# Cross-attention with a quantised feed-forward on 8 cores: one load queue, context product first, normalisation on VectorE, four transpose banks

## The chip, the cores and the metric

The kernel runs on all 8 cores of one Trainium2 chip. Every core executes the same program on its own 512 tokens; nothing is exchanged between cores. The metric is the device time in microseconds of the slowest core. Engines: TensorE (PE) for matmuls and transposes, VectorE (DVE), ScalarE (ACT), GpSimd (POOL), SyncE (SP), which here only issues transfers.

## What is computed

The reference, cut to what matters (batch 2, 2048 tokens of 512 features, 128 context rows per batch, 16 heads of 32):

```python
h = layernorm(x)                                   # mean and variance over the 512 features
Q, K, V = h @ W_Q, ctx @ W_K, ctx @ W_V            # split in 16 heads of 32
s = where(mask, -inf, Q K^T / sqrt(32)); attn = softmax(s)
x = x + (attn V) @ W_O
h = layernorm(x)
xd, wd = mx_quantise(h), mx_quantise(W_F)          # blocks of 32, scaled to a 6-bit grid, scaled back
out = x + xd @ wd.T + bias
```

## The kernel before

Each core takes 512 tokens as four tiles of 128 (TILES = 4, index i) and the 512 features as four chunks of 128 (KC = 4, index c or k). The order of all work is written out by hand, one instruction stream for each engine, and semaphores join them. Float32 products that need precision are made of three float32r products: an operand is split into a rounded part `hi` (a copy on ScalarE) and the rest `lo` (a subtraction, on VectorE for most, on GpSimd for some).

The head, up to the query products, goes like this.

Loads. SP issues the four tiles of x (L273), wq in two halves (L275), wf, wv, wo and the bias (L276 to L279). ScalarE issues the mask, ctx (L459) and wk in two halves (L465) from its own queue.

Mask. VectorE and TensorE build from the mask row the columns `valid`, `mask_bias`, `first` and the matrix `pick` (L607 to L625), which replaces masked context rows. TensorE multiplies ctx with `pick` into the transposed context (L862), ScalarE copies it out as ctxT, and TensorE makes the keys of chunk c from wk and ctxT (L871).

Normalisation of tile i. VectorE: bn_stats (L603), bn_aggr (L594), veps = variance + eps (L598), nmean = - mean (L599). GpSimd: rstd = veps to the power of -1/2 (L309), shift = nmean * rstd (L315). ScalarE: xn = x * rstd + shift (L469). TensorE: four transposes (xT, L821 through the helper) into one of two banks. ScalarE copies them out as xnT hi, VectorE makes xnT lo (L590). xT(2) and xT(3) wait until the bank has been read by xnT_lo(0) and xnT_lo(1).

Queries and maxima. The queries of chunk c are 12 matmuls of 512 columns (L884). They start when xnT lo of all tiles and wq lo of chunk c are there, and stand behind the keys in TensorE's stream. maxima(c, i) (L902) multiplies the queries with keys laid out by head (k_diag, made on GpSimd, L336), and VectorE takes the largest entry of each head (row_max, L665). There are three banks for it: matmul number n waits for row_max number n - 3. max_rows(g) (L910) transposes the maxima of two chunks, once VectorE has eight more of them, and ScalarE negates them (neg_max). The score products begin at L933 when queries_lo(3) is done.

Weight scales. w_scales(i) on VectorE is a block maximum over one quarter of wf (amax, L670), a scale (scl, L676) and its reciprocal (rscl, L682), and waits for wf's transfer. GpSimd divides by them (w_over) and ScalarE rounds to the grid. Groups 0 and 1 stand around queries_lo(0), groups 2 and 3 behind the last row_max.

GpSimd's stream in the head: constants, then the four rstd and shift pairs with two small selections between them, then a memset of row_max (128 x 1024, L341), then k_diag and two quarters of wq lo.

TensorE also runs matmuls whose result nobody reads (keep_warm, L835): one at the start, seven ahead of the first transposes.

## Time and profile before

| | |
|---|---|
| runs shown | 90.28, 90.44, 88.16 us, median 90.28 |
| profiled execution | 88.02 us |
| its span, first to last instruction, slowest core (3) | 86.3 us |
| spans of the eight cores | 84.4 to 86.3 us |
| busy of the span on core 3 | PE 91%, DVE 64%, POOL 54%, ACT 44% |
| chain that ended last | PE 61%, DMA 19%, ACT 6%, DVE 6% |

The span leaves out 1.7 us of the profiled execution's time, which lie before the first and after the last instruction. "Busy" of TensorE includes matmuls that run slowly. A span is that of one core; the slowest of eight counts.

### The profile page before, as it was taken

The page shows a single profiled execution, that of the slowest core. Times are in us where ns is not written, and L with a number is a line of the kernel's source. Part 1 is how long each engine was busy: PE and PEld are TensorE (multiplying, and loading weights), DVE is VectorE, ACT ScalarE, POOL GpSimd, SP SyncE. Part 2 cuts the span into 40 slices and gives each one's busy share as a digit, 9 for nine tenths or more (in the row PEclk, how much of TensorE's full clock was granted, in tenths as well). Part 3 has the DMA queues.
Part 4 walks back from the last instruction along what each step waited for, and adds up shares of the span by engine and source line. Part 5 has one row for each costly group of instructions (what it writes and reads, how often), then busy time and mean ns, then how long its engine had stood idle before and what let it go on. Part 6 is the DMA issues. An engine that isn't in the chain of part 4 may idle for free.

```text
span 86.3 us, 1498 instructions; the slowest of 8 cores (84.4 to 86.3 us)
## 1 busy us (share of the span) xinstructions
PE 78.2 (91%) x558; PEld 58.6 (68%) x558; DVE 55.3 (64%) x121; ACT 38.1 (44%) x59; POOL 47.0 (54%) x73
## 2 busy tenths in 40 slices
PE   0799849799999998999999999999999989999970
PEld 0689739688868773543647655878788768778770
DVE  0153774768999684768762938656499996705840
ACT  2403396763021349746979494200025653450200
POOL 6230652029999708980860824150025789899920
PEclk9999999999999999999999999999999999999999
DMA  0979989999892000000000000000000000001253
GB/s 5 223 145 345 244 255 327 294 317 368 279 296 72 0 0 0 0 0 0 11 0 0 0 11 0 0 0 0 0 8 0 0 0 0 0 0 52 107 224 103
DMA packets 5289, 7.96 MB, mean 92 GB/s; under 512 B 290, under 2 KB 2594, under 8 KB 5282
## 3 DMA queue, kind: packets, MB, share of 16 engines
q1 hardware_dynamic: 4080, 6.55, 23.9%
q10 hardware_dynamic: 1202, 1.31, 6.0%
q8 instruction: 4, 0.07, 0.4%
q14 instruction: 3, 0.02, 0.1%
HBM read 6.82 MB, written 1.05 MB: 91 GB/s over the span
## 4 chain that ended last, share of the span: by engine, by line
PE 61%; DMA 19%; ACT 6%; DVE 6%; SPq 3%; issue 2%
DMA wf_raw<-in_L_ffn_weight 19%; PE scores L828 13%; PE scores L1030 7%; PE bank L1030 7%; PE scores L884 6%; PE bank L821 5%; PE bank L976 5%; PE scores L933 4%; PE bank L962 4%; PE bank L950 3%; PE bank L918 3%; PE bank L902 3%; SPq L273 2%; ACT wv_raw L523 2%; DVE q L590 2%
## 5 line engine op out<-in xcount | busy, mean ns | idle before, releaser
L309 POOL TENSOR_TENSOR rstd<-veps,mhalf 128x1 f32<-128x1 f32 x8 | 4.4, 551 | 13.8 <-DVE nmean L599 13.7
L665 DVE TENSOR_REDUCE row_max<-bank 128x4 f32<-128x512 f32 x16 | 10.3, 682 | 2.2 <-PE bank L902 2.2
L563 ACT ACTIVATE wq_raw<-x,nmean 128x512 f32<-128x512 f32 x4 | 2.9, 724 | 12.0 <-DVE nmean L599 12.0
L902 PE MATMUL bank<-k_diag,q 128*128 128x512 f32 x16 | 7.5, 487 | 0.1
L377 POOL TENSOR_TENSOR wf_raw<-grid,scl 128x512 f32<-128x512 fp8e4 x4 | 4.2, 1047 | 6.0 <-ACT grid L485 6.0
L336 POOL TENSOR_TENSOR k_diag<-k,head_rows 128x512 fp32r<-128x512 f32 x4 | 4.1, 1040 | 5.2 <-ACT k L456 5.2
L402 POOL TENSOR_TENSOR xnT_lo<-xn,xnT_hi 128x512 fp32r<-128x512 f32 x3 | 3.9, 1286 | 5.5 <-DVE xnT_hi L719 5.5
L828 PE MATMUL scores<-wo_hi,xnT_hi 128*128 128x512 f32 x16 | 6.7, 419 | 0.0
L835 PE MATMUL bank<-ident 128*128 128x128 f32 x16 | 4.1, 440 | 2.8 <-POOL upper L299 2.8
L485 ACT ACTIVATE grid<-ratio 128x512 fp8e4<-128x512 f32 x8 | 5.0, 628 | 3.4 <-POOL ratio L366 3.4
L884 PE MATMUL scores<-xnT_hi,wq_hi 128*128 128x512 f32 x16 | 6.3, 397 | 0.0
L828 PE MATMUL scores<-wo_lo,xnT_hi 128*128 128x512 f32 x16 | 6.3, 395 | 0.0
L828 PE MATMUL scores<-wo_hi,xnT_lo 128*128 128x512 f32 x16 | 6.3, 395 | 0.0
L884 PE MATMUL scores<-xnT_hi,wq_lo 128*128 128x512 f32 x16 | 6.3, 394 | 0.0
L884 PE MATMUL scores<-xnT_lo,wq_hi 128*128 128x512 f32 x16 | 6.3, 392 | 0.0
L715 DVE TENSOR_TENSOR xn<-xn,bank 128x512 f32<-128x512 f32 x4 | 2.8, 689 | 5.5 <-PE bank L976 5.5
L469 ACT ACTIVATE xn<-x,shift,rstd 128x512 f32<-128x512 f32 x4 | 3.3, 813 | 6.0 <-POOL shift L315 6.0
L1030 PE MATMUL scores<-wf_hi,k_diag 128*128 128x256 f32 (+1 forms) x24 | 5.8, 327 | 0.0
L1030 PE MATMUL bank<-wf_hi,k_diag 128*128 128x512 f32 x16 | 5.5, 416 | 0.2 <-ACT k_diag L456 0.2
L976 PEld LDWEIGHTS bank<-ctx_sb,spread 128*128 128x128 f32 x32 | 4.0, 191 | 2.6 <-DVE ctx_sb L710 1.7
L366 POOL TENSOR_TENSOR ratio<-wf_raw,rscl 128x512 f32<-128x512 f32 x4 | 4.2, 1050 | 2.7 <-DVE rscl L682 2.7
L871 PE MATMUL bank<-ctxT,wk_raw 128*128 128x128 f32 x32 | 4.2, 280 | 1.5 <-DMA wk_raw<-in_L_xattn_W_K 1.5
(117 smaller groups left out, 204.5 us busy)
## 6 DMA issues: line engine op xcount, KB each, us to landing
x<-in_x SPq DMA_DIRECT2D x4, 256.0 KB, 6.7
wk_raw<-in_L_xattn_W_K ACTq DMA_DIRECT2D x2, 512.0 KB, 12.0
wq_raw<-in_L_xattn_W_Q SPq DMA_DIRECT2D x2, 512.0 KB, 13.2
wf_raw<-in_L_ffn_weight SPq DMA_DIRECT2D x1, 1024.0 KB, 16.2
wv_raw<-in_L_xattn_W_V SPq DMA_DIRECT2D x1, 1024.0 KB, 18.1
wo_raw<-in_L_xattn_W_O SPq DMA_DIRECT2D x1, 1024.0 KB, 17.3
out_x<-x SPq DMA_DIRECT2D x3, 256.0 KB, 2.1
ctx_sb<-in_ctx ACTq DMA_DIRECT2D x1, 256.0 KB, 6.7
```

The lines of the kernel that those rows point to most:

```text
L309: nc.gpsimd.tensor_tensor(rstd[at], veps[at], mhalf[:], ALU.pow).then_inc(rstd_ready, 1)
L366: nc.gpsimd.tensor_tensor(blocks(ratio[:, m % 2, :]), blocks(src), per_block(rscl[:, m, :]), ALU.mult).then_inc(ratio_ready, 1)
L377: nc.gpsimd.tensor_tensor(blocks(dequantised(m)), blocks(grid[:, m % 2, :]), per_block(scl[:, m, :] if m < TILES else dscl[:, m - TILES, : ...
L485: nc.scalar.activation(grid[:, m % 2, :], ratio[:, m % 2, :], ACT.Copy, bias=-TIE, saturate=False).then_inc(grid_ready, 1)
L665: nc.vector.tensor_reduce(row_max[:, i, c // 2, c % 2:P:DH], bank_mx[n % 3].rearrange("p (h k) -> p h k", k=P), AX_X, ALU.max).then_inc(mx ...
L821: last = nc.tensor.transpose(dst[:, col(k)], src[:, col(k)], ident[:])
L828: done = nc.tensor.matmul(dst, lhs(a, k), rhs(c, k), start=first and n == 0, stop=last and n == len(terms) - 1)
L871: last = nc.tensor.matmul(bank_k[:, col(c)], wk_raw[:, k, col(c)], ctxT[:, k, :], start=k == 0, stop=k == KC - 1)
L884: last = nc.tensor.matmul(bank_q[c % 2], wq[a][:, k, col(c)], xnT[b][:, k, :], start=k == 0 and n == 0, stop=k == KC - 1 and n == 2)
L902: nc.tensor.matmul(bank_mx[n % 3], q2[:, 0, c, col(i)], k_diag[:, c, :, :].rearrange("p h k -> p (h k)"), start=True, stop=True).then_inc( ...
L976: last = nc.tensor.matmul(bank_ex[:, col(t)], spread[:, t, :], rec[:, c, :], start=True, stop=True)
L1030: done = nc.tensor.matmul(ff[:, columns], xdT[part][i % 2][:, k, :], wf[c][:, k, columns], start=part == 0 and k == 0 and c == 0, stop=par ...
```

## The change

All loads but the mask go through SP's queue, in the order x tile 0, ctx, x tiles 1 to 3, wk, wq, wf and the rest as before. On TensorE the context product and its wait come ahead of the first transposes, and six of the eight matmuls of keep_warm go (seven in one place become one). xn is made on VectorE by one tensor_scalar that subtracts the mean and multiplies with rstd; nmean and shift of the first normalisation go. The tiles' transposes have a bank each. On VectorE the mask steps come first and the norms are woven between the statistics; all xnT_lo parts come behind the last norm. Behind Q, queries_lo(0) comes ahead of w_scales(0), and w_scales(1) to (3) stand at the end of the rounds c = 1 to 3 instead of at their old places.

```diff
--- before.py
+++ after.py
@@ -118,7 +118,6 @@
         veps = sb("veps", [P, 2, TILES])
         nmean = sb("nmean", [P, 2, TILES])
         rstd = sb("rstd", [P, 2, TILES])
-        shift = sb("shift", [P, TILES])
         warm = sb("warm", [P, 1])
 
         ratio = sb("ratio", [P, 2, D])
@@ -131,7 +130,7 @@
         bank_st = [es.enter_context(nc.psum_tensor(f"scores{i}", [P, 2, 512], F32)) for i in range(2)]
         bank = [bank_st[i // 2][:, i % 2, :] for i in range(4)]
         bank += [es.enter_context(nc.psum_tensor(f"bank{i}", [P, 512], F32))[:] for i in range(4, 8)]
-        bank_xT = bank[0:2]
+        bank_xT = bank[0:4]
         bank_q = bank[2:4]
         bank_ctx, bank_k = bank[4:6]
         bank_mx = bank[4:6] + bank[7:8]
@@ -215,7 +214,6 @@
         f_stat = sem("f_stat")
         f_var = sem("f_var")
         f_rstd = sem("f_rstd")
-        f_shift = sem("f_shift")
         xn_ready = sem("xn_ready")
         xT_full = sem("xT_full")
         xnT_hi = sem("xnT_hi")
@@ -271,6 +269,10 @@
         def _(sp):
             for i in range(TILES):
                 sp.dma_start(x1[:, i, :], x_tile[i]).then_inc(x_in[i], 16)
+                if i == 0:
+                    sp.dma_start(ctx_sb[:], ctx).then_inc(ctx_in, 16)
+            for h in range(2):
+                sp.dma_start(wk_raw[:, :, half(h)], by_k(w_k)[:, :, half(h)]).then_inc(wk_in[h], 16)
             for h in range(2):
                 sp.dma_start(wq_raw[:, :, half(h)], by_k(w_q)[:, :, half(h)]).then_inc(wq_in[h], 16)
             sp.dma_start(wf_raw[:], by_k(w_f)).then_inc(wf_in, 16)
@@ -305,26 +307,22 @@
             def inverse_deviation(s, i, var, rstd_ready):
 
                 at = (slice(None), s, slice(i, i + 1))
-                pool.wait_ge(var, 2 * (i + 1))
+                pool.wait_ge(var, (1 + s) * (i + 1))
                 nc.gpsimd.tensor_tensor(rstd[at], veps[at], mhalf[:], ALU.pow).then_inc(rstd_ready, 1)
 
-            def scale_shift(i):
-
+            def x_deviation_in(i):
                 inverse_deviation(0, i, f_var, f_rstd)
-                pool.wait_ge(f_rstd, i + 1)
-                nc.gpsimd.tensor_tensor(shift[:, i:i + 1], nmean[:, 0, i:i + 1], rstd[:, 0, i:i + 1],
-                                        ALU.mult).then_inc(f_shift, 1)
-
-            scale_shift(0)
+
+            x_deviation_in(0)
 
             nc.gpsimd.affine_select(out=head_rows[:], in_=head_rows[:], compare_op=ALU.is_ge, fill=0.0, base=0,
                                     pattern=[[-DH, HPC]], channel_multiplier=1).then_inc(const_raw, 1)
-            scale_shift(1)
+            x_deviation_in(1)
             pool.wait_ge(const_raw, 7)
             nc.gpsimd.affine_select(out=head_rows[:], in_=head_rows[:], compare_op=ALU.is_ge, fill=0.0, base=DH - 1,
                                     pattern=[[DH, HPC]], channel_multiplier=-1).then_inc(rows_ready, 1)
-            scale_shift(2)
-            scale_shift(3)
+            x_deviation_in(2)
+            x_deviation_in(3)
 
             def wq_low(c):
                 pool.wait_ge(wq_hi, c + 1)
@@ -456,22 +454,13 @@
                 nc.scalar.activation(dst, src, ACT.Copy, scale=scale).then_inc(ready, 1)
 
             nc.scalar.dma_start(m_u8[:], mask).then_inc(mask_in, 16)
-            nc.scalar.dma_start(ctx_sb[:], ctx).then_inc(ctx_in, 16)
             act.wait_ge(const_raw, 6)
 
             nc.scalar.activation(warm[:], mhalf[:], ACT.Exp).then_inc(table_loaded, 1)
-
-            for h in range(2):
-                nc.scalar.dma_start(wk_raw[:, :, half(h)], by_k(w_k)[:, :, half(h)]).then_inc(wk_in[h], 16)
-
-            def x_norm(i):
-                act.wait_ge(f_shift, i + 1)
-                nc.scalar.activation(xn[:, i, :], x1[:, i, :], ACT.Identity, bias=shift[:, i:i + 1],
-                                     scale=rstd[:, 0, i:i + 1]).then_inc(xn_ready, 1)
 
             def xT_hi(i):
                 act.wait_ge(xT_full, i + 1)
-                copy(xnT[0][:, :, col(i)], by_chunk(bank_xT[i % 2]), xnT_hi)
+                copy(xnT[0][:, :, col(i)], by_chunk(bank_xT[i]), xnT_hi)
 
             def wq_part(c):
                 act.wait_ge(wq_in[c // 2], 16)
@@ -485,17 +474,13 @@
                 nc.scalar.activation(grid[:, m % 2, :], ratio[:, m % 2, :], ACT.Copy, bias=-TIE,
                                      saturate=False).then_inc(grid_ready, 1)
 
-            x_norm(0)
-            x_norm(1)
-            xT_hi(0)
             act.wait_ge(ctxT_full, 1)
             copy(ctxT[:], by_chunk(bank_ctx), ctxT_ready)
-            x_norm(2)
+            xT_hi(0)
             xT_hi(1)
-            x_norm(3)
             xT_hi(2)
+            xT_hi(3)
             wq_part(0)
-            xT_hi(3)
             wq_part(1)
             act.wait_ge(k_full, 1)
             copy(k2[:, 0], by_chunk(bank_k), k_hi)
@@ -602,48 +587,62 @@
                 dve.wait_ge(x_in[i], 16)
                 nc.vector.bn_stats(stats[:, 0, i, :], x1[:, i, :]).then_inc(f_stat, 1)
 
+            def x_variance(i):
+                dve.wait_ge(f_stat, 2 * i + 2)
+                nc.vector.tensor_scalar(veps[:, 0, i:i + 1], mv[:, 0, i, 1:2], EPS_LN, None, ALU.add).then_inc(f_var, 1)
+
+            def x_norm(i):
+                dve.wait_ge(f_rstd, i + 1)
+                nc.vector.tensor_scalar(xn[:, i, :], x1[:, i, :], mv[:, 0, i, 0:1], rstd[:, 0, i:i + 1],
+                                        ALU.subtract, ALU.mult).then_inc(xn_ready, 1)
 
             dve.wait_ge(mask_in, 16)
             nc.vector.tensor_copy(m_row[:], m_u8[:]).then_inc(m_row_ready, 1)
             dve.wait_ge(mask_col_full, 1)
             nc.vector.tensor_scalar(valid[:], bank_mask_col[:, 0:1], -1.0, 1.0, ALU.mult, ALU.add).then_inc(
                 valid_ready, 1)
-            nc.vector.tensor_scalar(mask_bias[:], bank_mask_col[:, 0:1], MASKED, None, ALU.mult).then_inc(
-                mask_step, 1)
-            x_stats(0)
             dve.wait_ge(valid_ready, 1)
             dve.wait_ge(const_ready, 2)
             nc.vector.tensor_scalar(v_diag[:], ident[:], valid[:], None, ALU.mult).then_inc(mask_step, 1)
-            mean_variance(0, 0, f_stat)
+            nc.vector.tensor_scalar(mask_bias[:], bank_mask_col[:, 0:1], MASKED, None, ALU.mult).then_inc(
+                mask_step, 1)
             dve.wait_ge(before_full, 1)
             nc.vector.scalar_tensor_tensor(first[:], bank_first[:, 0:1], 0.0, valid[:], ALU.is_equal,
                                            ALU.mult).then_inc(mask_step, 1)
-            to_scale_shift(0, 0, f_stat, f_var)
-            x_stats(1)
             dve.wait_ge(mask_step, 3)
             dve.wait_ge(spread_mask_full, 1)
             nc.vector.scalar_tensor_tensor(pick[:], bank_mask[:, 0:P], first[:], v_diag[:], ALU.mult,
                                            ALU.add).then_inc(pick_ready, 1)
+            x_stats(0)
+            mean_variance(0, 0, f_stat)
+            x_variance(0)
+            x_stats(1)
+            x_norm(0)
             mean_variance(0, 1, f_stat)
-            to_scale_shift(0, 1, f_stat, f_var)
-            for i in range(2, TILES):
-                x_stats(i)
-                mean_variance(0, i, f_stat)
-                to_scale_shift(0, i, f_stat, f_var)
+            x_variance(1)
+            x_stats(2)
+            x_norm(1)
+            mean_variance(0, 2, f_stat)
+            x_variance(2)
 
             def xnT_lo_part(i):
                 dve.wait_ge(xnT_hi, i + 1)
-                lo(xnT[1][:, :, col(i)], by_chunk(bank_xT[i % 2]), xnT[0][:, :, col(i)], xnT_lo)
+                lo(xnT[1][:, :, col(i)], by_chunk(bank_xT[i]), xnT[0][:, :, col(i)], xnT_lo)
 
             def wq_lo_part(c):
                 dve.wait_ge(wq_hi, c + 1)
                 lo(wq[1][:, :, col(c)], wq_raw[:, :, col(c)], wq[0][:, :, col(c)], wq_lo[0])
 
+            x_stats(3)
+            x_norm(2)
+            mean_variance(0, 3, f_stat)
+            x_variance(3)
+            x_norm(3)
             xnT_lo_part(0)
             xnT_lo_part(1)
             xnT_lo_part(2)
+            xnT_lo_part(3)
             wq_lo_part(0)
-            xnT_lo_part(3)
             wq_lo_part(1)
             dve.wait_ge(k_hi, 1)
             lo(k2[:, 1], by_chunk(bank_k), k2[:, 0], k_lo)
@@ -691,19 +690,17 @@
                 dve.wait_ge(wf_hi, i + 1)
                 lo(wf[1][:, :, col(i)], by_chunk(bank_wfT), wf[0][:, :, col(i)], wf_lo)
 
+            queries_lo(0)
             w_scales(0)
-            queries_lo(0)
-            w_scales(1)
             for c in range(1, KC):
                 row_maxima(c - 1, 0)
                 row_maxima(c - 1, 1)
                 queries_lo(c)
                 row_maxima(c - 1, 2)
                 row_maxima(c - 1, 3)
+                w_scales(c)
             for i in range(TILES):
                 row_maxima(3, i)
-            w_scales(2)
-            w_scales(3)
 
             def reciprocals(c):
                 dve.wait_ge(sum_full, c + 1)
@@ -837,10 +834,9 @@
             def xT(i):
 
                 pe.wait_ge(xn_ready, i + 1)
-                if i >= 2:
-
-                    pe.wait_ge(xnT_lo, i - 1)
-                transpose_chunks(bank_xT[i % 2], xn[:, i, :]).then_inc(xT_full, 1)
+                if i == 3:
+                    pe.wait_ge(mask_step, 3)
+                transpose_chunks(bank_xT[i], xn[:, i, :]).then_inc(xT_full, 1)
 
             pe.wait_ge(const_ready, 2)
             keep_warm(1, bank_warm)
@@ -854,13 +850,13 @@
 
             nc.tensor.matmul(bank_first[:, 0:1], upper[:], valid[:], start=True,
                              stop=True).then_inc(before_full, 1)
-            keep_warm(7, bank_warm)
-            xT(0)
+            keep_warm(1, bank_warm)
             pe.wait_ge(pick_ready, 1)
             pe.wait_ge(ctx_in, 16)
             for k in range(KC):
                 last = nc.tensor.matmul(bank_ctx[:, col(k)], ctx_sb[:, col(k)], pick[:], start=True, stop=True)
             last.then_inc(ctxT_full, 1)
+            xT(0)
             xT(1)
             pe.wait_ge(ctxT_ready, 1)
             for c in range(KC):
```

## Rows read from the trace of the kernel before

**Rows 1.** Spans: core, us from first to last instruction, mean granted TensorE clock.

```profile
core 2: 85.5 us, clock 1.000
core 3: 86.3 us, clock 1.000
...
core 7: 84.4 us, clock 1.000
```

**Rows 2.** Chain that ended last on core 3: start us, us, what.

```profile
4.04 16.21 DMA wf_raw<-in_L_ffn_weight
...
21.45 0.66 DVE q L590
...
22.74 0.68 DVE scl L676
...
23.61 0.64 DVE row_max L665
...
34.38 0.98 PE scores L933 x9
```

**Rows 3.** The same chain on core 7.

```profile
16.17 4.38 PE scores L884 x18
...
28.91 0.49 PE bank L910 x4
...
32.36 0.98 PE scores L933 x12
```

**Rows 4.** Timeline of core 2: start us, us, what [idle before, releaser].

```profile
8.93 1.06 PE L862 MATMUL bank<-pick,ctx_sb 128*128 128x128 f32 x8
...
16.04 0.47 PE L884 MATMUL scores<-xnT_hi,wq_hi 128*128 128x512 f32 x1
...
23.58 0.19 PEld L902 LDWEIGHTS bank<-k_diag,q 128*128 128x128 f32 x1 [1.45 <-DVE row_max L665]
```

**Rows 5.** Timeline of core 3's head.

```profile
1.30 0.38 ACTq L459 DMA_DIRECT2D ctx_sb<-in_ctx  x1
...
5.29 0.16 DVE L619 SCALAR_TENSOR_TENSOR first<-scores,valid 128x1 f32<-128x1 f32 x1
...
7.83 0.70 DVE L603 BATCH_NORM_STATS2 stats<-x 128x6 f32<-128x512 f32 x1 [2.27 <-DMA x<-in_x]
...
8.45 0.34 DVE L625 SCALAR_TENSOR_TENSOR pick<-bank,first,v_diag 128x128 f32<-128x128 f32 x1
...
9.20 0.56 POOL L309 TENSOR_TENSOR rstd<-veps,mhalf 128x1 f32<-128x1 f32 x1 [2.52 <-DVE nmean L599]
...
12.63 0.95 POOL L341 MEMSET row_max<- 128x1024 f32 x1
...
15.38 0.63 ACT L456 ACTIVATE wq_hi<-wq_raw 128x512 fp32r<-128x512 f32 x1 [0.59 <-DMA wq_raw<-in_L_xattn_W_Q]
...
16.65 0.68 DVE L590 TENSOR_TENSOR xnT_lo<-scores,xnT_hi 128x512 fp32r<-128x512 f32 x1
...
17.75 0.47 PE L884 MATMUL scores<-xnT_hi,wq_hi 128*128 128x512 f32 x1
```

**Rows 6.** Groups of VectorE by line and form: busy us, mean ns.

```profile
L598 DVE TENSOR_SCALAR veps<-mv 128x1 f32<-128x1 f32 x8 | 1.1, 142 | 0.1
```

**Rows 7.** Core 3 by stretch: PE, PEld, DVE, ACT, POOL busy, PEclk, DMA share, GB/s.

```profile
0.00:6.00 6.00, 3.21 (x12) 2.76 (x13) 1.60 (x9) 1.49 (x2) 2.18 (x14) 1.00 0.55 106
6.00:10.00 4.00, 4.00 (x22) 4.00 (x22) 2.06 (x8) 0.81 (x1) 1.33 (x6) 1.00 0.98 309
```

**Rows 8.** Two lines of VectorE: duration ns least/median/most, starts, form.

```profile
L616 DVE TENSOR_SCALAR v_diag<-ident,valid x1: 269/269/269, 4.9 to 4.9; 128x128 f32<-128x128 f32 x1
...
L719 DVE CAST xnT_hi<-xn x4: 427/428/1264, 47.6 to 59.6; 128x512 fp32r<-128x512 f32 x4
```

**Rows 9.** Timeline of TensorE on core 0.

```profile
5.12 3.33 PE L835 MATMUL bank<-ident 128*128 128x128 f32 x14
...
9.10 1.86 PE L862 MATMUL bank<-pick,ctx_sb 128*128 128x128 f32 x8
```

## The prediction

> **What bounds the kernel now.** I read the spans of the cores first: the slowest of the profiled run is core 3 with 86.3 us, the fastest core 7 with 84.4 [rows 1]. The same program differs by 1.9 us, so the question is which stretch differs. The chains of waits of these two cores answer it. From the first score product (line 933) to the end both take the same: 86.3 - 34.38 = 51.9 us on core 3 and 84.4 - 32.36 = 52.0 us on core 7 [rows 1 to 3]. The change touches nothing behind that point but the place of two scale groups on VectorE. Ahead of it two terms differ. One is the start of the query products, call it Q: 17.75 us on core 3, 16.04 on core 2, 16.17 on core 7 [rows 3 to 5]. The other is the stretch from Q to line 933: 32.36 - 16.17 = 16.2 us on core 7, 34.38 - 17.75 = 16.6 on core 3. On core 2 it is 85.5 - 52.0 - 16.04 = 17.5; there TensorE's weight load for the maxima stood 1.45 us until a row_max of VectorE [rows 1, 4]. So a core's span is Q + (16.2 to 17.5) + 52.
>
> The timeline of core 3's head shows what sets Q. wq's first half lands and ScalarE starts wq_hi at 15.38 after 0.59 idle. The copy xnT_hi(3) is queued behind it, then xnT_lo(3) follows on VectorE (16.65), then wq_lo(0), then Q at 17.75 [rows 5]. Standing ahead of tile 3 in ScalarE's queue, the wait for wq costs about a microsecond. The keys product ends just before Q and is no more than level with it.
>
> In the stretch behind Q the chain of core 3 runs from wf's landing (4.04 + 16.21 = 20.25) over two scale groups to the first row_max at 23.61, and TensorE waits for that [rows 2]. One scl of 16 elements took 0.68 there, where a tensor_scalar of one element takes 0.14 [rows 2, 6].
>
> **The change, part by part.**
>
> *Loads.* All go through one queue in the order x0, ctx, x1, x2, x3, keys, queries. The bytes ahead of and with wq's first half are as before if both queues moved evenly: 4 x 0.262 + 0.262 + 1.049 + 0.524 = 2.88 MB. So I leave its landing at 15.4 on core 3. Core 3 moved 6 us x 106 GB/s = 0.64 MB up to 6 us and then 309 GB/s [rows 7]. That puts the end of x1 (0.79 MB) at 6.5, of x3 (1.31 MB) at 8.2 and of the first keys half (1.84 MB) at 9.9; with an estimated 0.7 until the semaphore they are there at 7.2, 8.9 and 10.6. x1 was there at 7.83 [rows 5], so it gains 0.6. SP issues three more transfers at about 0.4 each (the ctx row) [rows 5]; wq is issued 1.2 later, at about 4 us, which costs nothing because over 1.7 MB are still queued ahead of it then. ScalarE's queue loses three issues and waits for nothing because of it.
>
> *Normalisation.* Removed: four ScalarE instructions and four on GpSimd (shift), both in the chain of each tile, and four nmean on VectorE. Added on VectorE: four instructions on 128x512. No such row exists. A copy from SBUF to SBUF of that size takes 0.428 [rows 8]. A tensor_scalar with a pointer takes 0.269 on 128 elements; with 384 elements more at the pace of the bn_stats (0.70 for 512, about 1 ns an element) that gives 0.67 [rows 5, 8]. I take 0.45, since scl, also a tensor_scalar, shows the copy's habit of waiting for GpSimd; bounds 0.43 and 0.67, four times: 1.0 us between them.
>
> The Trainium skill (VectorE: DVE Perf Modes, The perf-mode tier table) has float32 tensor_scalar from SBUF at double rate like a copy. By it the sum is the lower bound; by the 0.269 row alone it is 1.0 higher. The trace has no 512-element case to decide it.
>
> *VectorE's queue up to Q.* The mask steps now come first. `first` is at 5.29 and pick (0.34) follows directly, so x_stats(0) starts at 5.75 instead of 4.28, and pick no longer stands behind x1 (8.45 before) [rows 5]. For each tile then: bn_stats 0.60 start to start, bn_aggr and veps some 0.2 each with their waits (veps alone 0.14), GpSimd's pow 0.56 with 0.1 on either side, norm 0.38 [rows 5, 6]. The loop is veps, 0.85 to norm, 0.38 to aggr, 0.22 to the next veps: 1.45. veps(0) is at 6.7, veps(3) at 11.05, plus 0.3 for a late x1: 11.3. norm(3) starts at 12.2. Four lo instructions of 0.60 run from 12.6 to 15.0, wq_lo(0) (0.69) follows: Q could be 15.7. Where wq lands at 15.4, Q is 15.4 + 0.63 + 0.69 + 0.05 = 16.8. The slow rate adds 1.0 to the first number only.
>
> *Port.* One copy of line 719 took 1.264 instead of 0.428 [rows 8]: it started during a GpSimd tensor_tensor. norm(3) becomes free exactly when GpSimd begins its row_max memset of 0.95 [rows 5]. Whether a memset blocks it no row shows: 0 to 0.9. I take half, 0.45. The Trainium skill (SBUF — State Buffer, Who interferes with whom) says a two-port VectorE instruction and a GpSimd instruction exclude each other; by it norm(3) would pay all 0.9.
>
> *Four banks.* xT(2) and xT(3) no longer wait for xnT_lo(0) and (1). Those now come after all the norms, from 12.6 on, so with two banks xT(2) could not start before 13.2 and the second keys group, queued behind it, neither. Four banks undo that delay and give nothing beyond it. The wait on mask_step, added for the bank that `first` was read from, is over at 5.5.
>
> *Context first, six warm matmuls fewer.* The eight passes start at 5.9 and ctxT is ready near 8.4, which is hidden: the keys wait for wk at 10.6. But TensorE loses 12 of the 14 filler passes, 3.33 / 14 = 0.24 each or 2.8 us, and now has gaps (5.6 to 5.9, 7.7 to 8.0, 8.9 to 9.6). In the trace of before its matmuls run at half pace first: eight passes of line 862 took 1.86 us on core 0 at 9.10 and 1.06 on core 2 at 8.93 [rows 4, 9], after filler without a gap from 5.12 to 8.2. The granted clock reads 1.00 in core 3's stretches [rows 7]; the pace says 1.2 and 2.4 GHz. With gaps I expect full pace only near 12 to 14.5. From 9.7: xT(1) 0.85, eight passes of keys 1.86 from 10.6, xT(2) 0.85, keys, xT(3), then sixteen passes. With the rise at 13.2, xT(3) ends at 14.7 and the keys at 16.4: under the 16.8 of core 3. With the rise at 14.1, the keys end at 16.8, xnT_lo(3) at 16.3 and Q is 17.0. Bounds: 15.8 (never in the way) and 19.5 (half pace through all the keys). I take 17.1 for the worst of eight cores.
>
> *VectorE behind Q.* queries_lo(0) goes ahead of w_scales(0), and one w_scales stands in each round. From Q: lo(0) 3.7 (21.45 - 17.75 [rows 2, 5]); amax 4.3; scl, rscl; row_max(0) 5.45; round one ends 8.8; w_scales(1) to 9.9; lo(2) 11.1; row_max(1,3) ends 12.95. Core 7, without a stall, had TensorE's max_rows at 28.91 - 16.17 = 12.7 [rows 3]; it will be at 13.1. So 16.2 + 0.4 = 16.6; waits of scl for GpSimd (0.68 instead of some 0.2 [rows 2]) add 0 to 1.0, and I take 0.1. Against core 2's 17.5 that is 0.8 better, against core 3's 16.6 nothing. w_scales(3) ahead of row_max(3,0) may hold maxima(3,3) by 0.2; w_scales(2) and (3) leave their old place behind row_max(3,3). The tail of 52.0 keeps its length: it was the same on cores 3 and 7, whose earlier waits for VectorE differ.
>
> Sum: Q 17.1 + 16.7 + 52.0 = 85.8 for the slowest core, against 86.3. The profiled execution has 88.0 for a span of 86.3, 1.7 outside it. 85.8 + 1.7 = 87.5 us. (The runs shown have 88.16 to 90.44 with a median of 90.28; the profiled one lies at their low end, and so does this forecast.)
>
> **Rivals.**
>
> *Nothing saved.* The norm runs at the slow rate and the memset blocks it: Q = 15.7 + 1.0 + 0.9 = 17.6, with 16.8 behind it: 17.6 + 16.8 + 52.0 + 1.7 = 88.1. For it: the 0.269 row, the 1.264 row. Against: scl behaves like the copy, and only one of four norms meets the memset.
>
> *Clean gain.* The queue delivers, full pace comes by 12.3, no port waits: Q = 15.9 on every core, 16.4 behind it: 15.9 + 16.4 + 52.0 + 1.7 = 86.0. For it: cores 2 and 7 had Q at 16.0 and 16.2 already. Against: core 3's landing of wq at 15.38 would have to come 0.9 earlier, by the queue alone.
>
> *Slower: TensorE stays at half pace through the keys.* It is one mechanism, the filler taken away. Line 871's 32 passes and three transposes then run from 9.7 to 19.5, Q = 19.6: 19.6 + 16.6 + 52.0 + 1.7 = 89.9. A rise at W ends the keys at (W + 19.5) / 2; so it decides over the gain from W = 16, where Q is 17.8 and the sum is 88.1. For it: core 0's half pace at 9.1 after a much denser start. Against: from 10.6 on TensorE has no gap. The Trainium skill (TensorE: Matmul & The Clock Gate, Why this matters for your kernels) wants the engine kept busy without gaps before it gives the full clock; by this rule the removed filler is paid in the keys. The spacing on cores 0 and 2 agrees.
>
> **How the numbers follow.** Forecast 0.45 (own range 87.0 to 88.0), nothing saved 0.20, clean gain 0.20, slower 0.15. A measurement of this kernel tells about 2%, 1.8 us, from no change. Over 2% faster is below 86.3: the clean gain, 0.20. Over 2% slower is above 89.8: most of the half-pace case, 0.12. Within: 0.68. The range is 86.0 to 89.7: it reaches the clean gain's centre, holds the port and rate bounds, and takes in the late rises up to where slower begins.
>
> **What would show it.** Right: Q at 16.8 to 17.2 on the slowest core, wq_hi starting within 0.1 of the landing, norm at 0.43 to 0.5 with one near 1.3 behind the memset, eight keys passes at 1.86 in the first group and 1.06 in the last, row_max(0) 5.5 behind Q, line 933 16.7 behind Q. Wrong: wq's first half landing before 14.5 or after 16 on most cores (the queue matters by itself), norms at 0.67, line 862 already at full pace, or line 933 to the end other than 52.0.

## The result, and the profile after

| | before | after |
|---|---|---|
| runs beside each other, median | 88.91 us (87.94 to 90.44, 6 runs) | 89.56 us (88.70 to 89.99, 6 runs) |
| profiled execution, span of its slowest core | 88.02 us, 86.3 us (core 3) | 89.06 us, 87.3 us (core 4) |
| start of the query products Q, mean and latest of eight cores | 16.68, 17.75 us | 17.63, 18.70 us |
| from Q to the first score product, mean | 16.78 us | 16.80 us |
| from there to the end | 51.9 to 52.0 us | 51.9 to 52.3 us |

The changed kernel is slower by 1.4%: ratio 1.0139, 95% interval 1.0087 to 1.0192. Ratios, here and below, leave out executions over 1.5% longer than the fastest of the same kernel, or with the cores of one half of the chip slower at a lower granted clock. The forecast was 87.5 us, half a microsecond under the profiled execution of before. In the same terms as the prediction, the slowest core has now 18.70 + 16.75 + 51.9 = 87.3 us, and the execution 1.7 more. Of the three terms only Q moved by more than 0.15.

The page of the changed kernel (core 4), the busy line and the group of the keys product:

```profile
PE 79.5 (91%) x546; PEld 59.1 (68%) x546; DVE 57.2 (65%) x121; ACT 35.5 (41%) x55; POOL 46.2 (53%) x69
...
L867 PE MATMUL bank<-ctxT,wk_raw 128*128 128x128 f32 x32 | 5.9, 352 | 0.3 <-DMA wk_raw<-in_L_xattn_W_K 0.3
```

A matmul of the keys product (line 867, 871 before) has a mean of 352 ns; before, on core 3, it was 280. The share of busy TensorE is the same 91% as before: a matmul at half pace counts as busy for twice as long. The chain that ended last on core 4 tells where the start of the query products (line 880) is lost; before, the chain of core 3 had nothing but wf's landing up to 20.25 us [rows 2]. Columns are start, duration, what:

```profile
3.13 8.22 DMA wk_raw<-in_L_xattn_W_K
11.48 2.04 PE bank L867 x8
13.53 0.85 PE scores L818 x4
14.38 1.71 PE bank L867 x8
16.09 0.62 PE scores L818 x4
16.73 0.61 ACT xnT_hi L454
17.36 0.69 DVE xnT_lo L575
18.05 0.61 DVE wq_lo L575
18.70 4.41 PE scores L880 x18
...
35.45 0.97 PE scores L929 x12
```

From the landing of wk's first half on, TensorE itself is the chain. The fourth tile's transposes (the second line 818) stand in its queue behind two keys groups, and behind them come one copy on ScalarE and two instructions of VectorE. The timeline of TensorE on the same core, with what it waited for in brackets, shows the pace:

```profile
5.89 2.08 PE L857 MATMUL bank<-pick,ctx_sb 128*128 128x128 f32 x8
8.59 1.11 PE L818 MATMUL scores<-ident,xn 128*128 128x128 f32 x4 [0.63 <-DVE xn L596]
10.10 1.12 PE L818 MATMUL scores<-ident,xn 128*128 128x128 f32 x4 [0.39 <-DVE xn L596]
11.48 2.04 PE L867 MATMUL bank<-ctxT,wk_raw 128*128 128x128 f32 x8 [0.27 <-DMA wk_raw<-in_L_xattn_W_K]
...
14.17 1.91 PE L867 MATMUL bank<-ctxT,wk_raw 128*128 128x128 f32 x8
...
16.52 1.95 PE L867 MATMUL bank<-ctxT,wk_raw 128*128 128x128 f32 x16
```

Before, on core 3, the same group took half of that:

```profile
12.58 1.13 PE L871 MATMUL bank<-ctxT,wk_raw 128*128 128x128 f32 x8 [0.99 <-DMA wk_raw<-in_L_xattn_W_K]
```

In the changed kernel eight passes (a pass is one matmul as the trace counts them) take 2.04 us, then 1.91, and in the last group sixteen take 1.95. That is 0.24 a pass at first and 0.12 at the end, the levels of 1.2 and 2.4 GHz. Before, the first keys group took 1.13 to 1.16 us on all eight cores; now it takes 2.04 or 2.05 on seven, and 1.13 only on core 2. The stretches of core 4 (columns as in [rows 7]) show the granted clock at 1.00 all the same, in the second of them with half pace nearly throughout:

```profile
6.00:10.00 4.00, 3.08 (x12) 2.38 (x12) 3.26 (x10) 0.85 (x2) 1.43 (x4) 1.00 0.94 267
10.00:16.00 6.00, 5.63 (x25) 5.26 (x26) 4.70 (x11) 1.53 (x3) 2.00 (x3) 1.00 1.05 338
```

Between 6 and 10 us TensorE is busy for 3.08 us; it was busy for all 4.00 before [rows 7]. On core 2, where the pace had risen by the second transposes, Q stands at 16.51, and another chain sets it. Its TensorE rows:

```profile
9.95 0.66 PE L818 MATMUL scores<-ident,xn 128*128 128x128 f32 x4 [0.39 <-DVE xn L596]
11.34 1.13 PE L867 MATMUL bank<-ctxT,wk_raw 128*128 128x128 f32 x8 [0.74 <-DMA wk_raw<-in_L_xattn_W_K]
...
16.51 0.50 PE L880 MATMUL scores<-xnT_hi,wq_hi 128*128 128x512 f32 x1 [0.48 <-DVE wq_lo L575]
```

There the end of VectorE's queue decides. An instruction in it that took longer than foreseen is the same on every core: the fourth norm, beside GpSimd's memset. From core 4's timeline of VectorE and of GpSimd:

```profile
10.99 0.55 DVE L596 TENSOR_SCALAR xn<-x,mv,rstd 128x512 f32<-128x512 f32 x1
...
12.39 0.95 POOL L339 MEMSET row_max<- 128x1024 f32 x1
...
12.48 1.14 DVE L596 TENSOR_SCALAR xn<-x,mv,rstd 128x512 f32<-128x512 f32 x1 [0.67 <-POOL rstd L311]
```

So the theory, A in what follows, was: the removed filler keeps TensorE at half pace through the keys, and this delays Q; the memset costs 0.6 us on a chain that lies under it. The rivals were that the memset or VectorE's longer queue is the cost, or the single load queue.

### The profile page after: what moved, and what is told of

Same layout as the page of the kernel before. It is cut to its first block, busy times and chain, and to the rows that moved or that the text cites. A ratio compares the mean times of both kernels' runs of the same rounds, so it can differ in the third digit from the quotient of the medians.

```text
span 87.3 us, 1465 instructions; the slowest of 8 cores (85.5 to 87.3 us)
## 1 busy us (share of the span) xinstructions
PE 79.5 (91%) x546; PEld 59.1 (68%) x546; DVE 57.2 (65%) x121; ACT 35.5 (41%) x55; POOL 46.2 (53%) x69
## 4 chain that ended last, share of the span: by engine, by line
PE 72%; DMA 9%; DVE 7%; ACT 5%; SPq 2%; issue 1%
PE scores L825 13%; DMA wk_raw<-in_L_xattn_W_K 9%; PE scores L880 9%; PE scores L1026 7%; PE bank L1026 7%; PE bank L818 5%; PE bank L972 5%; PE bank L946 5%; PE bank L958 5%; PE bank L867 4%; PE scores L929 4%; PE bank L914 3%; PE bank L898 2%; DVE row_max L664 2%; SPq L271 2%; PE scores L818 2%
## 5 line engine op out<-in xcount | busy, mean ns | idle before, releaser
L867 PE MATMUL bank<-ctxT,wk_raw 128*128 128x128 f32 x32 | 5.9, 352 | 0.3 <-DMA wk_raw<-in_L_xattn_W_K 0.3
L867 PEld LDWEIGHTS bank<-ctxT,wk_raw 128*128 128x128 f32 x32 | 5.5, 261 | 0.6 <-issue 0.6
L707 DVE RECIPROCAL ctx_sb<-bank 128x128 f32<-128x128 f32 x4 | 3.8, 951 | 2.9 <-PE bank L958 2.9
L428 POOL TENSOR_TENSOR x<-x,bias_rows 128x512 f32<-128x512 f32 x4 | 5.1, 1291 | 0.0
## 6 DMA issues: line engine op xcount, KB each, us to landing
wo_raw<-in_L_xattn_W_O SPq DMA_DIRECT2D x1, 1024.0 KB, 14.1
```

Of the source, the lines that this page charges most:

```text
L428: nc.gpsimd.tensor_tensor(x1[:, i, :], x1[:, i, :], bias_rows[:], ALU.add).then_inc(bias_added, 1)
L867: last = nc.tensor.matmul(bank_k[:, col(c)], wk_raw[:, k, col(c)], ctxT[:, k, :], start=k == 0, stop=k == KC - 1)
```

## The experiments

Each ratio is against the kernel before in runs on the same chip, with its 95% interval. Experiments 1 to 4 ran on one chip, 5 to 8 on a second, 9 to 11 on a third. Q is a mean over the eight cores of the profiled execution.

**1. Short matmuls in the gaps of the changed kernel.**

```diff
-            keep_warm(1, bank_warm)
+            keep_warm(2, bank_warm)
             pe.wait_ge(pick_ready, 1)
...
             last.then_inc(ctxT_full, 1)
+            keep_warm(1, bank_warm)
             xT(0)
+            keep_warm(1, bank_warm)
             xT(1)
+            keep_warm(2, bank_warm)
             pe.wait_ge(ctxT_ready, 1)
```

> The changed kernel with five idle matmuls of TensorE put back into the gaps of its head (two instead of one ahead of the context product, one ahead of xT(0), one ahead of xT(1), two behind xT(1)). Theory A, the missing filler leaves TensorE at half pace through the keys: the first eight passes of the keys (line 867 of the changed kernel, 1.86 to 2.05 us there) now take about 1.1, the query products start at 16.0 to 16.8 on every core instead of 16.5 to 18.7, the slowest span falls from 87.3 to about 85.5 and the ratio to the kernel before is 0.985 to 1.0. Theory B, the single queue or VectorE's longer list sets the start: it stays at 17.5 to 18.7 and the ratio at 1.01.

Ratio 0.9989 (0.9928 to 1.0050), median 88.34 us; Q 16.69 against 17.63. TensorE on core 1:

```profile
7.81 0.64 PE L832 MATMUL bank<-ident 128*128 128x128 f32 x2
8.70 0.69 PE L818 MATMUL scores<-ident,xn 128*128 128x128 f32 x4 [0.26 <-DVE xn L596]
...
10.21 0.66 PE L818 MATMUL scores<-ident,xn 128*128 128x128 f32 x4 [0.59 <-DVE xn L596]
10.70 0.61 PE L832 MATMUL bank<-ident 128*128 128x128 f32 x4
11.23 1.13 PE L870 MATMUL bank<-ctxT,wk_raw 128*128 128x128 f32 x8
```

On this core the pace had risen at 8.70: four transposes took 0.69 us there, 1.11 in the changed kernel. The gaps that stayed, 0.26 and 0.59, didn't undo it. The first keys group took 1.06 to 1.13 us on every core. Filler of no use in the result takes the loss back, the whole of it as far as the interval tells. The one late core, core 4 with Q at 18.10, is late by the load: its keys began only at 13.19, after a wait of 1.88 for wk.

Behind Q a part is lost again. To the first score product it took 17.17 to 17.19 us on the other seven cores, 16.72 to 16.77 on seven cores of the changed kernel. The traces differ in the first `scl` of VectorE, which here falls beside k_diag on GpSimd. On core 1:

```profile
21.72 2.04 POOL L334 TENSOR_TENSOR k_diag<-k,head_rows 128x512 fp32r<-128x512 f32 x2
21.78 1.02 DVE L675 TENSOR_SCALAR scl<-amax 128x16 f32<-128x16 f32 x1
```

On the seven cores this `scl` took 1.00 to 1.02 us, and 0.17 to 0.18 where the stretch was 16.72 to 16.77. Core 2 of the changed kernel, the only one there with the longer stretch (17.16), had it at 1.02.

**2. The memset of row_max early, in the changed kernel.**

```diff
+            nc.gpsimd.memset(row_max[:], 0.0).then_inc(max_zeroed, 1)
             x_deviation_in(0)
...
-            nc.gpsimd.memset(row_max[:], 0.0).then_inc(max_zeroed, 1)
             pool.wait_ge(rows_ready, 1)
```

> The changed kernel with GpSimd's memset of row_max moved from behind the fourth rstd to ahead of the first, where GpSimd is idle. Both theories: the fourth norm falls from 1.14 us to 0.55. Theory A (TensorE's half pace limits): xT(3) stands behind the keys on six of eight cores, so the start of the query products moves on the two fast cores by 0.6 and on the slowest not at all; ratio within 0.003 of the changed kernel's 1.014. Theory B (VectorE and its collision with GpSimd limit): every core's query products start 0.6 earlier and the ratio falls by 0.007.

Ratio 1.0115 (0.9938 to 1.0292), a wide interval; Q 17.97. The fourth norm now takes 0.55 us on all cores, and no gain is seen in the time: the first keys group still took 2.04 or 2.05 on seven of eight, and TensorE sets Q there. The profile alone excludes the memset as the cause of the loss; the interval is too wide to do so.

**3. Only the filler removed, in the kernel before.**

```diff
-            keep_warm(7, bank_warm)
+            keep_warm(1, bank_warm)
```

> The kernel before with nothing changed but its seven idle matmuls cut to one. Theory A: the eight passes of the context product take 1.86 to 2.1 on all cores, the keys begin at half pace, the query products start 0.8 to 1.5 later than in the kernel before and the ratio is 1.008 to 1.018, the whole loss of the change. Theory B: the keys still wait for wk, the filler was in nobody's way, ratio 1.000 within 0.003.

Ratio 1.0007 (0.9945 to 1.0068), Q 16.70 against 16.68. TensorE on core 1:

```profile
7.45 1.12 PE L821 MATMUL scores<-ident,xn 128*128 128x128 f32 x4 [1.56 <-ACT xn L469]
8.35 1.91 PE L862 MATMUL bank<-pick,ctx_sb 128*128 128x128 f32 x8
10.06 0.82 PE L821 MATMUL scores<-ident,xn 128*128 128x128 f32 x4
11.92 1.13 PE L871 MATMUL bank<-ctxT,wk_raw 128*128 128x128 f32 x8 [1.04 <-DMA wk_raw<-in_L_xattn_W_K]
```

This missed what theory A expected, and sharpened it: with the filler gone, the old order still reached full pace. Transposes, product and transposes follow one another from 7.45 to 10.9 without a gap, and the keys then come at 1.13 on this core and at 1.41 on the slowest. The filler alone is not the cause.

**4. Experiments 1 and 2 together.**

> The changed kernel with both: filler as in e1_fill and the memset as in e2_memset_early. Theory A: with TensorE at full pace the fourth norm becomes part of the path, so the memset now counts: query products 0.4 to 0.6 earlier than in e1_fill where wq has landed, about 15.7 to 16.2, slowest span about 85, ratio 0.98 to 0.99. Theory B: the same as e2_memset_early, ratio 1.007.

Ratio 0.9937 (0.9903 to 0.9971), median 87.85 us; Q 16.41. With TensorE at pace VectorE's chain is the next one, and Q is 0.28 us earlier than in experiment 1 (0.5% by the two ratios, whose intervals overlap; 0.98 to 0.99 was expected, and not reached). When Q comes hangs also on when wk lands. The stretch from the keys' first matmul to Q leaves that out, and it shows the early memset: 5.21 to 5.54 us on seven cores of experiment 1, 4.83 to 4.91 on five of this one (5.12 to 5.62 on the others). The four norms on core 0 by their line (least, median and most ns, first and last start):

```profile
L596 DVE TENSOR_SCALAR xn<-x,mv,rstd x4: 546/546/546, 7.5 to 12.0; 128x512 f32<-128x512 f32 x4
```

In GpSimd's timeline the memset has its new place, long before them:

```profile
2.80 0.95 POOL L316 MEMSET row_max<- 128x1024 f32 x1
```

**5. The first transposes ahead of the context product again, one keep_warm as in the change.**

```diff
             keep_warm(1, bank_warm)
+            xT(0)
...
             last.then_inc(ctxT_full, 1)
-            xT(0)
             xT(1)
```

> The changed kernel with one step undone: xT(0) again ahead of the context product on TensorE, still with one idle matmul. TensorE then works without a gap from the first transposes (8.2) over the context product (9.1) to xT(1) (about 11.0). Theory A, gaps and not the number of idle matmuls keep the pace low: the keys start at 11.5 to 12 with eight passes in 1.1 to 1.4 on most cores as in e3_before_one_warm; the query products start at 16.5 to 17.3; ratio 1.000 to 1.006. Theory A', the six matmuls count wherever they stand: the first keys group stays at 2.05, the ratio at 1.012. Theory B, VectorE sets it: query products at 17.5 as in the changed kernel.

Ratio 1.0042 (1.0004 to 1.0079), Q 17.52. TensorE on core 2, its slowest:

```profile
8.70 1.12 PE L818 MATMUL scores<-ident,xn 128*128 128x128 f32 x4 [2.82 <-DVE xn L596]
9.61 1.92 PE L858 MATMUL bank<-pick,ctx_sb 128*128 128x128 f32 x8
...
12.21 2.07 PE L867 MATMUL bank<-ctxT,wk_raw 128*128 128x128 f32 x8
...
14.87 1.06 PE L867 MATMUL bank<-ctxT,wk_raw 128*128 128x128 f32 x8
```

By the ratio the old order returns about two thirds of the loss, though on another chip; in the profiled execution (89.10 us, the median was 88.59) Q hardly moved, and theory A's 16.5 to 17.3 was missed. The second keys group took 1.06 on all cores, the first 1.16 to 2.07. From the keys' first matmul to Q the mean fell from 6.45 to 5.45 us, but the keys begin at 12.07 in the mean, not at 11.18: the context product stands behind the first transposes, and the keys behind both. The unbroken stretch begins at 8.70 on core 2, 1.25 us behind that of experiment 3, because VectorE's first norm comes later than ScalarE's did. That the rest of the loss goes with this delay is argued and not shown by itself.

**6. Experiment 4 with the loads on two queues as before.**

```diff
-                if i == 0:
-                    sp.dma_start(ctx_sb[:], ctx).then_inc(ctx_in, 16)
-            for h in range(2):
-                sp.dma_start(wk_raw[:, :, half(h)], by_k(w_k)[:, :, half(h)]).then_inc(wk_in[h], 16)
...
+            nc.scalar.dma_start(ctx_sb[:], ctx).then_inc(ctx_in, 16)
...
+            for h in range(2):
+                nc.scalar.dma_start(wk_raw[:, :, half(h)], by_k(w_k)[:, :, half(h)]).then_inc(wk_in[h], 16)
```

> e4_fill_memset with the loads as in the kernel before (ctx and wk on ScalarE's queue). If the single queue is worth something by itself, the first keys group starts later here (11.1 to 12.6 against 10.9 to 12.4), x1 lands up to 0.7 later, and the query products start 0.2 to 0.4 later than e4's mean of 16.41; ratio 0.997 against 0.994. If the 16 transfer engines are simply shared, means stay within 0.15 and the ratio within 0.002.

Ratio 1.0010 (0.9975 to 1.0046), Q 16.70 against 16.41. The single queue is a gain of about 0.3 us of Q, 0.7% by the ratios of two chips; the keys began at 11.36 in the mean in experiment 4 and at 11.73 here. Experiment 8, with one queue and on the same chip as this run, had Q at 16.08, so the gain may be larger: executions with one head alone differ by 0.33. On core 1 the load shows as wait twice, 0.32 ahead of the first keys group and 0.89 ahead of the second half's:

```profile
12.28 1.13 PE L870 MATMUL bank<-ctxT,wk_raw 128*128 128x128 f32 x8 [0.32 <-DMA wk_raw<-in_L_xattn_W_K]
...
16.07 2.05 PE L870 MATMUL bank<-ctxT,wk_raw 128*128 128x128 f32 x16 [0.89 <-DMA wk_raw<-in_L_xattn_W_K]
```

**7. Experiment 4 with the scales at their old places.**

```diff
+            w_scales(0)
             queries_lo(0)
-            w_scales(0)
+            w_scales(1)
...
-                w_scales(c)          # in the rounds c = 1 to 3
...
+            w_scales(2)
+            w_scales(3)
```

> e4_fill_memset with the weight scales at their places of the kernel before. The stretch from the first query product to line 929 had a mean of 16.85 in e4 and 16.78 in the kernel before. If the new places gain nothing, as these means say, the ratio stays at 0.994 within 0.003, with a wider spread between cores (16.2 to 17.5 against 16.7 to 17.2). If they were a gain (the prediction gave 0.8 on a core like core 2), the slowest spans rise by 0.3 to 0.5 and the ratio to 0.998.

Ratio 1.0029 (0.9991 to 1.0066). From Q to the first score product it took 17.95 to 18.13 us on six cores, 17.06 and 18.89 on the other two, against 16.73 to 17.19 in experiment 4. Neither branch of the expectation had it that large. VectorE on core 1:

```profile
19.62 0.69 DVE L669 TENSOR_REDUCE amax<-wf_raw 128x16 f32<-128x512 f32 x1 [1.64 <-DMA wf_raw<-in_L_ffn_weight]
...
23.66 1.22 DVE L664 TENSOR_REDUCE row_max<-bank 128x4 f32<-128x512 f32 x2
```

And on core 1 of experiment 4, with the scales at the change's places:

```profile
19.88 0.69 DVE L575 TENSOR_TENSOR q<-scores,q 128x512 fp32r<-128x512 f32 x1 [1.94 <-ACT q L454]
20.49 0.68 DVE L669 TENSOR_REDUCE amax<-wf_raw 128x16 f32<-128x512 f32 x1
...
21.57 1.22 DVE L664 TENSOR_REDUCE row_max<-bank 128x4 f32<-128x512 f32 x2
```

In the old places, the row_max that TensorE needs stands behind wf's landing and two scale groups, at 23.66 instead of 21.57. With Q this early, moving them is worth about a microsecond. In the kernel before, core 3 had its first row_max at 23.61 as well, with Q at 17.75 [rows 2, 5]: there a late Q hid most of this wait. What the move is worth at that Q was not tried alone.

**8. Experiment 4, and the last query copy ahead of the rounding on ScalarE.**

```diff
             negate_max(0)
+            queries_hi(3)
             round_to_grid(1)
-            wo_high(0)
-            queries_hi(3)
-            for c in range(1, KC):
+            for c in range(KC):
```

> e4_fill_memset and one step more: on ScalarE queries_hi(3) comes ahead of round_to_grid(1) and wo_high(0). In the kernel before these two stood 1.04 us in front of it while TensorE waited 0.81 and then 0.54 for what follows. If that wait is ScalarE's queue, line 929 comes 0.6 to 0.8 sooner after the query products (16.1 instead of 16.75) and the ratio falls to 0.985. If something else is as late (the maxima of VectorE), less than 0.2.

Ratio 0.9868 (0.9810 to 0.9926), median 86.83 us (86.72 to 87.71): this version beats both kernels. ScalarE in experiment 4 on core 0, behind neg_max:

```profile
30.71 0.62 ACT L474 ACTIVATE grid<-ratio 128x512 fp8e4<-128x512 f32 x1
...
31.23 0.62 ACT L454 ACTIVATE wo_hi<-wo_raw 128x512 fp32r<-128x512 f32 x1
...
31.75 0.59 ACT L454 ACTIVATE q<-scores 128x512 fp32r<-128x512 f32 x1
```

And here, on core 7:

```profile
31.73 0.60 ACT L454 ACTIVATE q<-scores 128x512 fp32r<-128x512 f32 x1 [0.33 <-PE scores L882]
```

The copy of q waits for TensorE, and no longer behind a grid and a wo_hi of 0.5 us each, start to start. The stretch behind Q shrank from a mean of 16.85 to 16.41 us: to 16.15 to 16.18 on the four cores whose first `scl` took 0.17 or 0.18, and to 16.59 to 16.75 on those where it took 0.81 to 1.02. Q itself is 0.33 earlier than in experiment 4, which the edit doesn't touch; that part lies between two executions on two chips.

**9. The changed kernel with all seven matmuls of keep_warm.**

```diff
-            keep_warm(1, bank_warm)
+            keep_warm(7, bank_warm)
```

> The changed kernel with the six idle matmuls back in their one place, so that only the order differs there: seven idle matmuls, context product, xT(0). Theory A (filler taken away together with the gaps of the new order costs the full pace in the keys): filler runs without a gap from 5.1 to 8.2 as in the kernel before, the context product starts near 8.4 and the first keys group takes 1.06 to 1.2 on at least six cores; mean start of the query products 16.5 to 16.8, ratio 0.997 to 1.002, like e1_fill. Theory A', the gaps behind the context product alone (0.4 to 0.9 each) keep the pace low: first keys group 2.05, ratio 1.01.

Ratio 0.9984 (0.9949 to 1.0019); Q 16.59. TensorE on core 1:

```profile
5.12 3.33 PE L832 MATMUL bank<-ident 128*128 128x128 f32 x14
8.24 1.92 PE L857 MATMUL bank<-pick,ctx_sb 128*128 128x128 f32 x8
9.95 1.27 PE L818 MATMUL scores<-ident,xn 128*128 128x128 f32 x8
11.38 1.13 PE L867 MATMUL bank<-ctxT,wk_raw 128*128 128x128 f32 x8 [0.16 <-DMA wk_raw<-in_L_xattn_W_K]
```

The first keys group took 1.06 to 1.13 on every core. The filler holds the context product back from 5.9 to 8.2 and costs nothing by it. The new order is harmless with the filler in place, as the missing filler was in the old order in experiment 3. The order is not alone here: the kernel holds all other parts of the change too, and the one queue among them is a gain.

**10. The changed kernel once more, on the third chip, with no edit.**

> The changed kernel once more, on the chip and beside the runs of this call. Every theory: ratio 1.014 within 0.006, query products at 16.5 to 18.7 with a mean of 17.6.

Ratio 1.0106 (1.0059 to 1.0154), so experiment 9 is 1.2% under it on the same chip, and the two kernels differ in six idle matmuls alone. The profiled execution (90.18 us, the median was 89.59) had Q at 17.80 in the mean and at 19.82 on its latest core, with 2.04 or 2.05 for the first keys group on six of eight. The loss is one of the kernel, not of a chip.

**11. The step of experiment 8 in the kernel before.**

> The kernel before with the one step of e8_queries_first: queries_hi(3) ahead of round_to_grid(1) and wo_high(0). If the step is independent of the change, the stretch from the first query product to line 933 falls by 0.5 from its mean of 16.8 and the ratio is 0.993 to 0.995, as from e4 to e8. If it needs the scales' new places, under 0.2 and 0.998.

Ratio 0.9945 (0.9906 to 0.9984). From Q to line 933 seven cores of the profiled execution took 16.36 us in the mean, against 16.78; core 6, at a granted clock of 0.977, took 19.5. The step is worth half a per cent without anything of the change.

The four banks for transposed tokens were not tried alone, nor the norms put back on ScalarE; what each is worth stays open.

## Why the prediction was wrong

**The step that failed** is the one under "Context first, six warm matmuls fewer": "With gaps I expect full pace only near 12 to 14.5", with the rise taken at 13.2 to 14.1, and from it "I take 17.1 for the worst of eight cores". On core 4 the second keys group, 14.17 to 16.08, still ran at 0.24 a pass: full pace came near 16. The prediction had the fourth tile's transposes, xT(3), done at 14.7 for a rise at 13.2; ScalarE's copy behind them began at 16.73. Of these 2.0 us, 0.9 are the later start of the keys (11.48, not 10.6) and the rest is half pace. From there to Q it is 0.61 + 0.69 + 0.61 and the handovers, 1.97 us. So the term was 18.70, not 17.1, and 1.6 us too small; the sum by it is 85.8 + 1.6 = 87.4, and the span was 87.3.

The mechanism of the rival "TensorE stays at half pace through the keys" is the one that happened, in part: not all 32 passes but 8 to 16 of them. I gave it 0.15. The rows had a warning: core 0 was at half pace still at 9.10, right behind the filler [rows 9]. The argument against it, "from 10.6 on TensorE has no gap", was true and didn't help, since the rise came only after the work that mattered. The Trainium skill (TensorE: Matmul & The Clock Gate, Why this matters for your kernels) asks for a TensorE kept busy before the full clock is given. The trace agrees in kind: the keys group took 2.04 us on core 4 after gaps of 0.63, 0.39 and 0.27, and 1.13 or less in experiments 1 and 9, where TensorE had no gap from 2.8 to past 8.2. Being busy early on was not enough, since the changed kernel had no gap from 2.79 to 7.97 either. Nor do gaps decide alone: core 2, with gaps of 0.46 and 0.39, was at full pace by 9.95. Which gap counts, and why that core differs, stays open. The prediction did list both the missing filler and the gaps of the new order, but priced them as "one mechanism, the filler taken away". It takes the two together: 1.0007 without the filler in the old order, 0.9984 for the whole change with the filler, 1.0139 and 1.0106 for the whole change without it.

**wk's landing** was estimated at 10.6; the keys began at 10.63 to 11.83, mean 11.2. That is still earlier than before (11.07 to 12.58), as the one queue was expected to bring; the 0.7 us assumed from the last byte to the semaphore was too hopeful, and no row of before shows it. Counted in the prediction's way on core 4 of the changed kernel (138 GB/s up to 6 us, then 267), wk's first half ends near 9.8, and it was there at 11.35: an estimate of 1.6.

**The norm** was taken at 0.45 between 0.43 and 0.67; it is 0.53 to 0.55. **The port:** the memset was half believed (0.45); it added 1.14 - 0.55 = 0.59 on every core. Of its 0.95 us, 0.86 lay behind the norm's start. Core 2, where nothing else was in the way, checks the whole chain: norm at 12.32 (12.2 predicted), Q at 16.51 where the prediction's 15.7 + 0.45 gives 16.15; the 0.36 between them are 0.12 of start and 0.24 of norm. The early memset of experiments 2 and 4, with 0.55 for the fourth norm on every core, shows the cause. The Trainium skill (SBUF — State Buffer, Who interferes with whom) has the two engines exclude each other at their shared port, which fits in kind; the wait it gives, 0.9, is more than the 0.59 added. By it Q on core 2 would have been 16.6, nearer to 16.51, but only because the norm, taken too small, makes up for the difference.

**wq's landing** as the bound of 16.8 was not seen in the changed kernel: wq_hi started at 14.77 to 17.22 without waiting for its load on any core, since it stands in ScalarE's queue behind the late xnT_hi(3).

**Behind Q** the prediction held on the slowest core: 16.7 forecast, 16.75 measured. On core 2 it had the stretch 0.8 shorter than the 17.5 of before, and it was 17.16: the first `scl` waited for GpSimd, for which the prediction had taken 0.1 of its 0 to 1.0. The steps inside it agree too; on core 1 of experiment 4, with Q at 16.18, lo(0) came 3.70 later, amax 4.31 and row_max 5.39 (3.7, 4.3 and 5.45 forecast). **The tail** of 52.0 stayed at 51.9 to 52.3. **Context first** was "hidden", which is right for its own duration; that it moves the dense part of TensorE's work away from the keys was priced too low.

The range, 86.0 to 89.7, held the 89.06 of the profiled execution and the median of 89.56, by its upper edge; the chance of 0.68 for "within 2%" covered it as well. The direction was wrong: a gain of 0.5 us was forecast, and a loss of 1.4% came.

## What to carry to other kernels

A filler matmul isn't priced by its own time but by the pace of what follows. When work moves on TensorE's queue, draw up where its gaps lie in the microseconds ahead of the first product that is on the path, and fill them if they come just ahead of it. Judge the pace by the spacing of equal matmuls, and weigh filler and order together, as each alone may show nothing. A chain that is hidden under another (here the memset's) is worth removing only together with the one above it.

## What the hardware showed that was not expected

The granted clock of the profile read 1.00 through stretches in which equal fp32 passes of 128 columns came every 0.24 us, and 0.12 to 0.13 a few microseconds later; the spacing tells the level, that column did not. A GpSimd memset, which reads nothing, lengthened a VectorE tensor_scalar of 128x512 from 0.55 to 1.14 us, and a GpSimd tensor_tensor of 128x512 lengthened one of 16 elements a row from 0.17 to 1.02. A tensor_scalar of that size with two pointers for its scalars takes 0.53 to 0.55 us where a plain copy takes 0.43 [rows 8].
